# A graph network on one core: the first gathers of each edge stage, the weights of the node update, and the adding of the experts' rows, each moved to an earlier stage

## The diff under test

1. `qkv` and `features` end, on POOL, with the four gathers of batch 0 of the stage that follows (`first_gathers`), behind POOL's wait for the scatters that make the table. They take their indices straight from `slot_dst`. The edge stages start with batch 1. The semaphores of the buffers (`loaded`) now live over both stages, and are cleared at the end of the second.
2. Wo, Ee, bo, gamma, beta and the types are loaded in `attention_edges`, by SP, into the memory of `qT`, once ACT has read `qT` for the last time. `node_update` loads only `hid`, and its y and yn lie in `qT` too.
3. `expert_add` is gone. `features` gathers the 25 tiles into `hid` first thing on POOL, ahead of the scatters, and DVE adds a chunk (five tiles, one instruction) ahead of normalizing it. ACT fills `pooled` with zero, in four instructions, in place of POOL.

```diff
-def phase(nc, title, *names):
+def phase(nc, title, *names, ends=()):
...
-    nc.clear_and_free_semaphores(flat)
+    nc.clear_and_free_semaphores(flat + [s for x in ends for s in x])
...
+def first_gathers(pool, rows, table, slot_dst, loaded, last_row):
+
+    for u in range(BT):
+        pool.indirect_dma_start(rows[:, 0, u, :], None, table, bass.IndirectOffsetOnAxis(ap=slot_dst[:, u:u + 1], axis=0),
+                                bounds_check=last_row, oob_is_err=False).then_inc(loaded[0], 16)
...
                 pool.wait_ge(m.kv_stored, NODE_TILES * 16)
+                first_gathers(pool, g["kv"], kv_d, g["slot_dst"], g["loaded"], last_row)
...
+            @block.sync
+            def _(sp):
+                one = bass.ds(layer, 1)
+                wo, gam, bet, bo, ee, types, _, _ = update_parts(qT)
+                sp.wait_ge(m.q_ready, BATCHES * ROW)
+                sp.dma_start(ee[:, :, :], t["Ee"][one].rearrange("a p h n -> p (a h) n")).then_inc(m.weights_loaded, 16)
+                sp.dma_start(wo[:, :, :], t["Wo"][one].rearrange("a p h n -> p (a h) n")).then_inc(m.weights_loaded, 16)
...
+                sp.dma_start(types[:, :], g["types_d"]).then_inc(m.weights_loaded, 16)
+                sp.wait_ge(m.weights_loaded, 96)
...
-                batches(pool, 0, BATCHES, SETS, step)
+                batches(pool, 1, BATCHES, SETS, step)
...
-                sp.dma_start(types[:, :], types_d).then_inc(m.types_loaded, 16)
                 sp.dma_start(hid[:, NODE_TILES - LENT:, :], g["h_d"]).then_inc(m.hid_back, 16)
-                sp.dma_start(ee[:, :, :], t["Ee"][one].rearrange("a p h n -> p (a h) n")).then_inc(m.wo_loaded, 16)
-                sp.dma_start(wo[:, :, :], t["Wo"][one].rearrange("a p h n -> p (a h) n")).then_inc(m.wo_loaded, 16)
...
-                pe.wait_ge(m.wo_loaded, 32)
...
-def expert_add(nc, t, sb, pb, g):
...
-                for u in range(NODE_TILES):
-                    v.wait_ge(m.loaded[u % XSETS], u // XSETS * 16 + 16)
-                    v.tensor_tensor(x[:, u, :], x[:, u, :], row[:, u % XSETS, :], ALU.add).then_inc(m.added, 1)
...
-                pool.memset(g["totals"][:, :, :], 0.0)
+                for u in range(NODE_TILES):
+                    pool.indirect_dma_start(more[:, u, :], None, xo_d, bass.IndirectOffsetOnAxis(ap=slot[:, u:u + 1], axis=0),
+                                            bounds_check=XTILES * P - 1, oob_is_err=False).then_inc(m.more_loaded[u // CT], 16)
...
                     pool.wait_ge(m.scattered[j], (CHUNKS + 1 - j) // 2 * CT * 16)
+                first_gathers(pool, g["kv"][:, :, :, 0:FROW], f_d, g["slot_dst"], g["loaded"], last_row)
...
                 def norm(c):
+                    us = slice(c * CT, (c + 1) * CT)
+                    v.wait_ge(m.more_loaded[c], CT * 16)
+                    v.tensor_tensor(x[:, us, :], x[:, us, :], more[:, us, :], ALU.add).then_inc(m.x_added, 1)
+                    v.wait_ge(m.x_added, c + 1)
                     normalize(v, c, lambda u: x[:, c * CT + u, :], xn, stats, mv, std, rstd, eps, m)
...
+                totals = g["totals"]
+                for h in range(H):
+                    act.activation(totals[:, h, :], eps[:, 0:1].broadcast_to((P, NP_)), ACT.Copy, scale=0.0)
                 deviations(act, 0, mv, std, eps, m)
```

More of the change, by code:

```diff
@@ L164, in build @@
                     qT = sb("qT", (P, H, NP_), F32, st)
+                    loaded = [nc.alloc_semaphore(f"kv_loaded{k}") for k in range(SETS)]
                     qkv(nc, t, sb, pb, locals(), layer)
-                    attention_edges(nc, t, sb, pb, locals())
-                node_update(nc, t, sb, pb, locals(), layer)
+                    attention_edges(nc, t, sb, pb, locals(), layer)
+                    node_update(nc, t, sb, pb, locals())
         x = sb("x", (P, NODE_TILES, D))
+        slot = sb("expert_slot", (P, NODE_TILES), I32)
         adjustment(nc, t, sb, pb, locals())
@@ L176, in build @@
             expert_tiles(nc, t, sb, pb, locals())
-            expert_add(nc, t, sb, pb, locals())
         with ExitStack() as st:
@@ L181, in build @@
                 a_placed = sb("a_placed", (3, NP_, H), BF16, src_st)
+                loaded = [nc.alloc_semaphore(f"feat_loaded{k}") for k in range(SETS)]
                 features(nc, t, sb, pb, locals())
@@ L1070, in _, with attention_edges @@
                     queries(c)
-def attention_edges(nc, t, sb, pb, g):
+def attention_edges(nc, t, sb, pb, g, layer):
     ident, ident_big, slot_dst, marks, kv = (g[k] for k in ("ident", "ident_big", "slot_dst", "marks", "kv"))
-    tile_row, kv_d, qT, totals = (g[k] for k in ("tile_row", "kv_d", "qT", "totals"))
+    tile_row, kv_d, qT, totals, loaded = (g[k] for k in ("tile_row", "kv_d", "qT", "totals", "loaded"))
     GH = H * H
@@ L1282, in _, with node_update @@
                     sums(b, None, b % SETS)
-def node_update(nc, t, sb, pb, g, layer):
-    hid, eps, totals, types_d = g["hid"], g["eps"], g["totals"], g["types_d"]
+def node_update(nc, t, sb, pb, g):
+    hid, eps, totals = g["hid"], g["eps"], g["totals"]
+    wo, gam, bet, bo, ee, types, y, yn = update_parts(g["qT"])
     with ExitStack() as st:
@@ L1708, in _ @@
                 outs(XTILES - 1, (XTILES - 1) % XSETS)
-def expert_add(nc, t, sb, pb, g):
-    x, slot, xo_d = g["x"], g["slot"], g["xo_d"]
-    with ExitStack() as st:
-        row = sb("ea_row", (P, XSETS, D), F32, st)
-        with phase(nc, "ea", f"loaded*{XSETS}", "added") as (block, m):
-            @block.gpsimd
-            def _(pool):
-                for u in range(NODE_TILES):
-                    if u >= XSETS:
-                        pool.wait_ge(m.added, u - XSETS + 1)
-                    pool.indirect_dma_start(row[:, u % XSETS, :], None, xo_d, bass.IndirectOffsetOnAxis(ap=slot[:, u:u + 1], axis=0),
-                                            bounds_check=XTILES * P - 1, oob_is_err=False).then_inc(m.loaded[u % XSETS], 16)
-            @block.vector
-            def _(v):
-                for u in range(NODE_TILES):
-                    v.wait_ge(m.loaded[u % XSETS], u // XSETS * 16 + 16)
-                    v.tensor_tensor(x[:, u, :], x[:, u, :], row[:, u % XSETS, :], ALU.add).then_inc(m.added, 1)
 def features(nc, t, sb, pb, g):
-    x, ident, eps, f_d, parts_d, a_placed, pos_node = (g[k] for k in ("x", "ident", "eps", "f_d", "parts_d", "a_placed", "pos_node"))
+    x, ident, eps, f_d, parts_d, a_placed, pos_node, slot, xo_d, more = (g[k] for k in (
+        "x", "ident", "eps", "f_d", "parts_d", "a_placed", "pos_node", "slot", "xo_d", "hid"))
     row = g["kv"][:, :, :, :].rearrange("p a b c -> p (a b c)")[:, 0:2 * CT * FROW].rearrange("p (j u c) -> p j u c", u=CT, c=FROW)
@@ L1749, in features @@
         dot = dots[:, 0:CT * 2 * H].rearrange("p (u a h) -> p u a h", a=2, h=H)
-        with phase(nc, "fe", "loaded", "turn", "ln_step", "std_ready", "banks_ready", "copied", "prod_ready", "biased", "weighted",
+        with phase(nc, "fe", "loaded", f"more_loaded*{CHUNKS}", "x_added", "turn", "ln_step", "std_ready", "banks_ready", "copied", "prod_ready", "biased", "weighted",
                    "wa_ready", "dots_ready", "rows_ready", "scattered*2", "parts_stored*2", "sources_loaded") as (block, m):
@@ L1862, in pooling_edges @@
     ident_big, slot_dst, slot_weight, marks = (g[k] for k in ("ident_big", "slot_dst", "slot_weight", "marks"))
-    tile_row, f_d, a_placed, totals = (g[k] for k in ("tile_row", "f_d", "a_placed", "totals"))
+    tile_row, f_d, a_placed, totals, loaded = (g[k] for k in ("tile_row", "f_d", "a_placed", "totals", "loaded"))
     feat = g["kv"][:, :, :, 0:FROW]
@@ L1879, in pooling_edges @@
         sc_ps, out_ps = pb(st, "pe_sc", (P, 2, 512)), pb(st, "pe_out", (P, 2, 512))
-        with phase(nc, "pe", "loaded", "const_ready", "turn", "idx_ready", f"feat_loaded*{SETS}", "src_ready", "edge_step",
+        with phase(nc, "pe", "loaded", "const_ready", "turn", "idx_ready", "src_ready", "edge_step",
                    "sel_ready", "scores_ready", "own_ready", "part_ready", "sum_ready", "low_ready", "exp_ready", "weights_ready",
-                   "sums_ready", "added") as (block, m):
+                   "sums_ready", "added", ends=(loaded,)) as (block, m):
             @block.gpsimd
@@ L1894, in step @@
                             feat[:, k, u, :], None, f_d, bass.IndirectOffsetOnAxis(ap=idx[:, k, u:u + 1], axis=0),
[L1895 to L1896 removed]
+                            bounds_check=last_row, oob_is_err=False).then_inc(loaded[k], 16)
+                batches(pool, 1, BATCHES, SETS, step)
             @block.sync
```

37 lines of the change are left out of this document (16 added, 21 removed).

## The computation

```
# L0_gnn, on layernorm(x): three rounds of
Q, K, V = h@Wq.T+bq, h@Wk.T+bk, h@Wv.T+bv            # 4 heads of 64
scores  = einsum('ehd,egd->ehg', Q[src], K[tgt]) / 8 # per edge, between heads
msg     = einsum('ehg,egd->ehd', softmax(scores), V[tgt]) + Ee[et]
m       = segment_sum(msg @ Wo.T + bo, src)
h       = relu(layer_norm(h + m, ln_g, ln_b))
# L0_ffn, on layernorm(x): one of 32 experts per node
idx = argmax(xf @ router_w.T + router_b)
out = relu(relu(xf @ W1[idx] + b1[idx]) @ W2[idx] + b2[idx])
# L1_gnn, on layernorm(x)
feats = x @ Ws + bs;  a_s, a_d = feats . aw_src, feats . aw_dst
w     = exp(-relu((a_s[src] + a_d[dst] + aw_e*elem + ab) / 20))
out   = segment_sum(w * feats[dst], src) / segment_sum(w, src)
# L1_ffn: routed feed-forward of 8 experts, then layer_norm
```

## The kernel as it stood

| | us |
|---|---|
| median of three runs | 5331.48 (5323.73 to 5346.85) |
| the profiled execution, its own time | 5390.1 |
| its span | 5388.4 |
| its mean granted clock of TensorE | 0.777 |

### One profiled run, no edit

One profiled execution on the slowest core, in us unless ns is written; L12 is line 12 of the kernel. 1 busy time (PEld: TensorE's weight loads), 2 busy tenths in 40 slices (PEclk: granted clock), 3 DMA queues, 4 the chain that ended last, 5 costly groups with the idle time before them and its releaser, 6 DMA issues. The chain is left out here.

```text
span 5388.4 us, 112781 instructions
## 1 busy us (share of the span) xinstructions
PE 3788.1 (70%) x36104; PEld 2984.4 (55%) x36105; DVE 2709.1 (50%) x8862; ACT 1470.8 (27%) x6244; POOL 2434.4 (45%) x2374
## 2 busy tenths in 40 slices
PE   4555554788888778888877888887845444554677
PEld 3333432577777547777754677776644344443566
DVE  7666664355555535555553455555434233333423
ACT  1222220233333123333321333333212112121122
POOL 2565665455555135555522555554024544454201
PEclk9999997787788888778778777777967555555579
DMA  1110004455445145555523555544025422222100
GB/s 59 40 40 17 1 1 138 132 142 142 137 140 143 39 130 141 143 139 142 140 63 95 143 138 140 138 138 119 30 87 162 69 64 65 66 66 65 38 25 19
DMA packets 213360, 503.39 MB, mean 93 GB/s; under 512 B 73625, under 2 KB 97781, under 8 KB 212200
## 3 DMA queue, kind: packets, MB, share of 16 engines
q0 software_dynamic: 149120, 429.71, 28.9%
q1 hardware_dynamic: 64119, 72.16, 4.6%
HBM read 430.59 MB, written 62.94 MB: 92 GB/s over the span
## 5 line engine op out<-in xcount | busy, mean ns | idle before, releaser
L1110 POOL DMA_INDIRECT kv<-kv_table,ae_idx x1248 | 1282.0, 1027 | 1064.9 <-ACT ae_idx L1143 724.6
L1253 PE MATMUL sc_ps<-ae_q,ae_kT 64*128 64x64 f32 x9984 | 834.8, 317 | 125.7 <-issue 124.6
L1253 PEld LDWEIGHTS sc_ps<-ae_q,ae_kT 64*128 64x128 f32 x9984 | 770.5, 228 | 232.6 <-issue 226.2
L1187 DVE TENSOR_REDUCE ae_own<-sc_ps 128x64 f32<-128x1024 f32 x312 | 382.1, 1225 | 841.7 <-PE sc_ps L1253 514.4
L1893 POOL DMA_INDIRECT kv<-feature_table,pe_idx x416 | 415.4, 998 | 427.8 <-ACT pe_idx L1927 299.8
L1266 PE MATMUL out_ps<-hid,kv 128*64 128x64 f32 x9984 | 524.8, 264 | 104.8 <-issue 79.4
L722 POOL DMA_INDIRECT edge_records<-rec_c,idx x416 | 422.9, 1017 | 373.8 <-ACT rec_c L482 259.6
L1120 ACT ACTIVATE ae_kT<-kT_ps 128x512 f32<-128x512 f32 x624 | 364.6, 595 | 737.8 <-PE kT_ps L1235 541.8
L1266 PEld LDWEIGHTS out_ps<-hid,kv 128*64 128x64 f32 x9984 | 446.5, 173 | 199.7 <-issue 178.1
L1171 DVE TENSOR_TENSOR totals<-totals,out_ps 128x32 f32 x2496 | 446.9, 179 | 209.4 <-DVE totals L1171 2.3
L1235 PE MATMUL kT_ps<-ident,kv 128*128 128x128 f32 x2496 | 474.9, 350 | 58.4 <-DMA kv<-kv_table,ae_idx 47.9
(11 more groups left out here) (436 smaller groups left out, 5631.7 us busy)
## 6 DMA issues: line engine op xcount, KB each, us to landing
kv<-kv_table,ae_idx POOLq DMA_INDIRECT x1248
et_w<-in_EW SPq DMA_DIRECT2D x56, 192.5 KB
qT<-qT SPq DMA_DIRECT2D x30, 320.0 KB
expert_in<-kv SPq DMA_DIRECT2D x14, 512.0 KB
et_xs<-expert_in SPq DMA_DIRECT2D x56, 128.0 KB
expert_out<-et_o POOLq DMA_DIRECT2D x56, 128.0 KB, 3.6
edge_records<-rec_c,idx POOLq DMA_INDIRECT x416
kv<-feature_table,pe_idx POOLq DMA_INDIRECT x416
```

The costliest lines, as they stand in the source:

```text
L1110: pool.indirect_dma_start(kv[:, k, u, :], None, kv_d, bass.IndirectOffsetOnAxis(ap=idx[:, k, u:u + 1], axis=0), bounds_check=last_row, oob ...
L1187: v.tensor_reduce(own[:, j, :, :].rearrange("p g x -> p (g x)"), sc_ps[:, j, :, :, :].rearrange("p e i (x w) -> p (e i x) w", w=W), axis=A ...
L1253: last = pe.matmul(sc_ps[:, k % 2, e, i, u * HW:(u + 1) * HW], kT[rows, u, i, :], q[rows, k % FEW, u, :, :].rearrange("p h w -> p (h w)"), ...
```

## Timing with the edit

Run time went down by 0.68%.

The changed kernel takes 5300.38 us (median of 8, 5289.12 to 5309.27), the kernel before beside it 5331.10 us (8 runs). The ratio is 0.9932 with a 95% interval of 0.9910 to 0.9954: 36 us less (25 to 48; the two medians are 31 us apart), where I had forecast 65. The sign came out; "faster by over 0.5%" holds for the ratio itself, while its interval just reaches past 0.995. The size did not come out: 5300.4 lies at the upper edge of my range of 5240 to 5300, just outside it. It is the time of the two first rivals together (5298).

A forecast was written before the change was run, and what follows sets the result against it. PE's work was taken to bound attention's middle, the change touching only the seams. Terms 11.1 + 22.5 + 28.2 + 3.7 = 65.5 us, scaled to 65 off the 5331.48 median, gave 5266 us; range 5240 to 5300.

The forecast's parts named there:

- the two first rivals: Features' engines starve beside POOL's gathers (chance 0.18, 5283 us); early gathers gain nothing at four seams (0.12, 5281); together 5298.
- The handovers, 11.1 us: Three qkv-to-attention seams: four gathers ahead of the barrier shorten the burst 5.2 us, less 1.5 of barrier delay: 3.7 each.
- nearly exact: At the qkv barrier, POOL's extra gathers would end near 985.4, SP arriving at 985.7: hidden with 0.3 us to spare.
- the slip: Delay of the qkv barrier from qT copies landing later beside the gathers: taken as 1.5 us, bounds 0 and 3.8.
- the handovers give nothing: Rival, chance 0.12: DMA engines limit the four seams, delays eat the 5.2 us at each; 14.8 less gained, 5281 us.
- Pooling, 3.7 us: Pooling's opening: burst 5.2 us shorter through gathers moved ahead, less 1.5 of barrier delay; bounds 0 and 5.2.
- The 2.8: Time assumed from the last scatter's start to its landing, in us, after which the moved gathers could begin.
- node_update, 22.5 us: Three node_update openings: with weights loaded during attention, PE begins with the barrier, 7.5 us sooner each; bounds 6 to 8.5.
- expert_add and features, 28.2 us: Merged expert_add and features: DVE's chain starts at 4116.67 instead of 4144.87, 28.2 us earlier; bounds 12 and 36.
- features starve: Rival, chance 0.18: PE crawls in features while POOL sends 25 gathers, then scatters; 16.5 us lost, 5283 us.
- nothing for DVE's port: Features: a shared-port rule would cost POOL up to 8.7 us in five chunks; the sum kept nothing of it.

The follow-up runs named there:

- the fill: Kernel before plus a POOL fill of half of kv at each qkv end, no gathers moved; untimed, barrier 10.71, 10.72 and 10.72 us after the last scatter.
- the small gathers: Kernel before plus four unread gathers of 16-byte rows at each qkv end; untimed, barrier 11.07, 11.06 and 11.14 us after the last scatter.

## Looking back

### Why the prediction was right in sign and too large

*The handovers, 11.1 us: the step that failed.* I let POOL reach the barrier "near 985.4", when its last gather is issued, called the cover "nearly exact", and gave 3.8 us, SP's wait once more, as the upper bound of the slip. The step that failed is POOL's arrival. POOL leaves its block only 1.23 us after its gathers have landed: in the changed kernel its DRAIN ends 13.8 us after the last scatter, where my sum had POOL at 8.1. The slip is 5.2 us: 1.4 to 1.7 for POOL's issue (the fill, the small gathers) and about 3.4 for the bytes, which land later. That qT also landed 2.6 us later did not count, as SP then waited 2.7 us more for POOL. My rival "the handovers give nothing" is what happened: 44.2 us to the second reduction before and 44.1 after. The size was forecast as 15 us gained at four seams; measured alone they cost 8 (0 to 15). The seams explain zero; where a loss beyond zero would lie I can't show.

The rule of the Trainium skill, DMA: Bandwidth & Descriptors, section Issuing engines are not separate DMA queues, that copies issued from different engines share the same 16 engines, agrees with SP's wait of 3.8, 6.4 and, with the small gathers, 3.9 us. I had given it as a possible full slip and then taken less than half.

*Pooling, 3.7 us.* The same step, and the term I had named beside it: the moved gathers start only when the last scatter has landed, 8.9 us after its start and not 2.8. The 2.8 was wrong for the kernel before already: by the trace that scatter landed 7.2 us after its start. In the three profiles with the handover the barrier came 19.4 to 21.5 us after the scatter, in eleven without it 11.9 to 16.5.

*node_update, 22.5 us.* Right: 24 us alone, 8.0 for a layer. PE begins with the barrier and the loads are in. What I had not seen is that these 7.5 us don't arrive one for one in a layer. Windows of the opening, after, layer 1:

```profile
1754.00:1758.00 4.00, 3.57 (x8) 0.85 (x8) 0.33 (x1) 1.28 (x1) 0.00 (x0) 0.50 0.73 240
1758.00:1763.00 5.00, 4.87 (x11) 3.03 (x11) 0.08 (x1) 0.00 (x0) 0.00 (x0) 0.50 0.04 18
1763.00:1767.00 4.00, 4.00 (x10) 2.81 (x10) 0.00 (x0) 0.00 (x0) 0.00 (x0) 0.50 0.00 0
1767.00:1772.00 5.00, 5.00 (x20) 3.37 (x19) 0.69 (x1) 0.00 (x0) 0.00 (x0) 0.96 0.02 3
```

The columns are the stretch, its length, then busy time of PE, its weight load, DVE, ACT and POOL, the granted clock, and the DMA engines' share and GB/s. The clock stays at 0.50 (1.2 GHz) until 13 us into the stage here; before, PE had started 7.6 us later and had only one group of eight products at the low level (3.75 us for the group, then 1.99), now two (3.78 each). So in this layer 5.0 of the 7.5 us arrive. In layer 2 it went the other way: three groups at the low level before (3.78, 3.78 and 3.60), one after (3.59), and 12.2 us less. A group with its small products at the low level takes 2.3 us more, which accounts for both layers. Which execution gets how many low groups is not something that the change sets, as far as I can see; the two layers make up the mean of 8.

*expert_add and features, 28.2 us.* The mechanism was right and the size 4 us too large by the profiles' means (23.8), 22 by the timed run, whose interval of 13 to 30 holds the forecast. DVE's addition of chunk 0 starts 8.2 us after the first gather, ACT's fill took 11.14 us and was hidden (forecast 12.7). My rival "features starve" came at half its size, 8 us of DVE ahead of chunk 2, more than the 4 that are missing; what gave the rest back I have not followed. As shown above, DVE stood there for PE's signal and not for instructions of its own. This stall ends 4.0 us after the last gather, though five scatters follow it; with three chunks sent first it is gone from there and back ahead of chunk 3.

Here a row contradicts what I kept from the profile before. I had given POOL nothing for DVE's port, because the scatter at 4171.95 was not lengthened beside TENSOR_SCALAR. In the profile after, the gather or scatter that starts inside one of the new additions takes 1.32, 1.80, 2.09, 1.74 and 1.73 us and not 0.97 to 1.00, 3.8 us in five chunks. The Trainium skill's SBUF — State Buffer, section Who interferes with whom, says that a DVE instruction with two SBUF inputs contends with a GpSimd instruction that reads SBUF; with these rows, whose gathers and scatters take their indices from SBUF, the trace agrees. The same section says that `tensor_tensor` was not seen to stall DMAs, and infers why; here the issue of a DMA by POOL takes up to 1.1 us longer beside it. I had weighed the page's rule for the other operations and not asked it of the operation that the change adds.

Terms against what was found: handovers 11.1 and 0, pooling 3.7 and 0, node_update 22.5 and 24, features 28.2 and 24: 65.5 and 48 by the seams, 38 by the three parts timed alone, 36 for the whole.

### What to carry to other kernels

Work moved ahead of a barrier is free only if every engine's arrival is known, with what it has in flight: a queue's wait that ends last names one candidate, and transfers that nobody waits for can still hold the stage's end. Look at the DRAIN at the end of each engine's block, not at the end of its last instruction. If a stretch after the barrier ends when a queue has been emptied, starting one consumer sooner buys nothing until the queue ends sooner. A long train of gathers from POOL goes with late signals of PE in the openings of this kernel; spreading it gained 20 us here, more than any handover. And "issue" or "remote" ahead of an instruction does not mean that it waited for nothing: read in the program what it waits for, and look at the other engine that waits for the same.

### What I had not expected of the hardware

POOL's DRAIN at the end of a block ended 1.23 us after its unwaited gathers had landed, in twelve of twelve ends of qkv, over landings 9.1 to 13.3 us after the last scatter. So the same four gathers hold a barrier until 2.5 us after the last of them is issued when they fetch 16 bytes a row and 5.9 us when they fetch 2 KB.

Beside POOL's trains of indirect DMAs (1.00 us each, 0.30 between) DVE stands up to 21.75 us at a time and goes on 1.5 to 5 us after the last gather. In the rows followed here its waits and ACT's end at an update of a semaphore of PE's, 5.1 to 22.5 us after the end of PE's row, where it is 0.01 us once the train is over. PE's own rows also hold smaller gaps of 1 to 2 us ("issue") that no semaphore in the trace explains. Why PE is late beside a train is open: a lack of instructions, as I inferred in the prediction, is one candidate, and no run here tests it, nor whether the code's being straight-line matters (ACT's code in features is a loop, and it stood as well). Where the train is cut, the stall is cut or moves to the next train.

The same kernel took 5331 to 5336 us in three sets of runs and 5397 in a fourth, and a layer of attention 796 to 821 us from one execution to the next with the burst as it is (786 to 806 with the burst spread).
